# Graph attention layer with a routed expert layer: node stage in another order with early loads, first stage with one statistics pass

## What was changed

- First stage: the statistics of a group are taken once; both reciprocal roots come from the one variance in one GpSimd instruction, and both normalised copies are made from x. The transposes of the next group are issued before the last tile's projection of this one, into one of two buffers. The shift of the bias is computed after the first tile's projection. The edge preparation is cut into eight parts, one after each of the groups 1 to 8; the packed edges are stored after group 10, and the edge loads wait for the projections' weights.
- Edge to node: the loads of the first two node groups are issued in the last slot of the edge stage, and the experts' weights are loaded by SyncE, one load in each node turn.
- Node stage: each transpose is separated from the matmuls that read it by other matmuls; VectorE takes the second sum first and the next group's attention rows last; the last two groups have two tiles each instead of three and one.
- End of the node stage: the pads are written from three queues as soon as the counts are known, ahead of the wait for the scatters; the list of the experts' turns is computed by four wide instructions instead of 21 narrow ones.

The rest of the edge stage and of the expert stage is as before. The core of the diff:

```diff
+        xT_st = [xT, hots[:, 0:GT * D].rearrange("p (k n) -> p k n", k=2)]
+        w_in = hots[:, GT * D:GT * D + 6 * D].rearrange("p (k n) -> p k n", k=2)
+        shift_cols = hots[:, GT * D + 6 * D:GT * D + 6 * D + 2 * P].rearrange("p (k n) -> p k n", k=2)
...
         def tiles_in(g):
-            return min(NT, TILES - g * NT)
+            return NT if g < NG - 2 else (TILES - (NG - 2) * NT) // 2
+
+        def tile_at(g):
+            return sum(tiles_in(j) for j in range(g))
+
+        def group_tiles(g):
+            return min(GT, TILES - g * GT)
...
+            for g in range(GROUPS + 1):
+                h0_out(g, group_tiles(g))
+                if g < GROUPS:
+                    x_tiles(xb, g + 1, group_tiles(g + 1), x_ld)
+                if g >= 1:
+                    qkv_out(g - 1, GT)
...
                 def slot(k, r, i):
+                    if not runs(k):
+                        sp.wait_ge(acc_out, 16 * (NCH - 3))
+                        sp.wait_ge(efT_ps, NCH)
+                        sp.wait_ge(ep_ps, NCH)
+                        node_in(0)
+                        node_in(1)
                     if runs(k + 1):
                         window_in(k + 1, 0)
...
-            node_in(0)
-            node_in(1)
+            def weights_in(n):
+                e = n // 2
+                if n % 2 == 0:
+                    sp.dma_start(m1_sb[:, e, :, :], M1[e, :, :].rearrange("(k p) n -> p k n", p=P)).then_inc(w_ld, 16)
+                else:
+                    sp.dma_start(m2_sb[:, e, :, :], M2[e, :, :].rearrange("(c p) n -> p c n", p=P)).then_inc(w_ld, 16)
+
             for g in range(NG):
                 if g + 2 < NG:
                     node_in(g + 2)
                 node_out(g)
+                if g < 2 * NE:
+                    weights_in(g)
+            assert NG >= 2 * NE
...
+            sp.wait_ge(pads_known, 1)
+            for e in range(3):
+                r0 = sp.value_load(pad_i[0:1, e:e + 1], min_val=0, max_val=NE * CAP - MT)
+                sp.dma_start(xs_rows[bass.ds(r0, MT), :].rearrange("(p t) d -> p (t d)", p=P), blank).then_inc(pads_out, 16)
+            sp.dma_start(xs_rows[NE * CAP:NE * CAP + MT, :].rearrange("(p t) d -> p (t d)", p=P), blank).then_inc(pads_out, 16)
...
+            pool.wait_ge(pads_known, 1)
+            for e in range(6, NE):
+                r0 = pool.value_load(pad_i[0:1, e:e + 1], min_val=0, max_val=NE * CAP - MT)
+                pool.dma_start(xs_rows[bass.ds(r0, MT), :].rearrange("(p t) d -> p (t d)", p=P), blank).then_inc(last_pads, 16)
...
             act.wait_ge(pool_const, 10)
+            act.wait_ge(shift_ready, 1)
...
+                rows_across(g)
+                if g == PACKED:
+                    act.wait_ge(pack_ready, 1)
+                    act.dma_start(epack[:, :].rearrange("(p r) f -> p r f", p=P), pk).then_inc(pack_stored, 16)
+                    act.dma_start(dst16[:].rearrange("(p r) -> p r", p=P), d16).then_inc(pack_stored, 16)
 
...
             for g in range(-1, NG + 1):
                 if node_turn(g):
...
+                    hidden(g, range(GC - 2))
                 if node_turn(g + 1):
                     across(attn_T, tiles_in(g + 1), t0_ps, t0_done, g + 2)
+                if node_turn(g):
+                    hidden(g, range(GC - 2, GC))
                 if node_turn(g - 1):
                     across(x3_T, tiles_in(g - 1), t2_ps, t2_done, g)
-
+                if node_turn(g + 1):
+                    across(x1_T, tiles_in(g + 1), t1_ps, t1_done, g + 2)
+
+            act.wait_ge(pads_known, 1)
+            for e in range(3, 6):
+                r0 = act.value_load(pad_i[0:1, e:e + 1], min_val=0, max_val=NE * CAP - MT)
+                act.dma_start(xs_rows[bass.ds(r0, MT), :].rearrange("(p t) d -> p (t d)", p=P), blank).then_inc(pads_out, 16)
             act.wait_ge(turns_known, 1)
             act.dma_start(mb2_b, mb2.rearrange("e d -> (e d)").partition_broadcast(P)).then_inc(mb2_ld, 16)
...
+            def rows_across(g):
+                pe.wait_ge(xn_ready, g + 1)
+                if g >= 1:
+                    pe.wait_ge(xT_ready, g)
+                transposes(xn, group_tiles(g), 0).then_inc(xT_ps, 1)
+
+            def projections(g, t):
+                n = g * GT + t
+                pe.wait_ge(xT_ready, g + 1)
+                if n >= 2:
+                    pe.wait_ge(qkv_ready, n - 1)
+                o_ = (2 + 2 * (t % 2)) * 512
+                for c0, c1 in ((0, 512), (512, 3 * D)):
+                    for k in range(2):
+                        last = nc.tensor.matmul(ps[:, o_ + c0:o_ + c1], xT_st[g % 2][:, k, t * P:(t + 1) * P], w_in[:, k, c0:c1],
+                                                start=k == 0, stop=k == 1)
+                last.then_inc(qkv_ps, 1)
+
+            rows_across(0)
+            pe.wait_ge(w_scaled, 1)
+            projections(0, 0)
             pe.wait_ge(shift_ready, 1)
...
+            for g in range(GROUPS):
+                for t in range(1 if g == 0 else 0, GT - 1):
+                    projections(g, t)
+                rows_across(g + 1)
+                projections(g, GT - 1)
+                if g == FIRSTS:
+                    pe.wait_ge(first_ready, 1)
+                    nc.tensor.matmul(bank(6)[:, 0:NCH], ones[0:NCH, :], first_diag[:, :], start=True, stop=True)
+                    for f in range(3):
+                        last = nc.tensor.matmul(bank(7)[0:1, f * P:f * P + NCH], first[:, f:f + 1], ident[0:NCH, 0:NCH], start=True, stop=True)
+                    last.then_inc(first_ps, 1)
+            projections(GROUPS, 0)
...
+                nc.tensor.matmul(at, ones[:, :], seen[:, 0:n, :].rearrange("p t e -> p (t e)"), start=False, stop=True).then_inc(rank_ps, 1)
+
+            attended_across(0)
+            projection(0)
+            first_across(0)
+            for g in range(NG):
+                n = tiles_in(g)
+                hidden(g, range(2))
+                if g >= 2:
+                    ranks(g - 2)
+                hidden(g, range(2, GC - 2))
+                if g + 1 < NG:
+                    attended_across(g + 1)
+                hidden(g, range(GC - 2, GC))
+                if g >= 1:
+                    second_across(g - 1)
+                if g + 1 < NG:
+                    projection(g + 1)
+                if g >= 1:
+                    router(g - 1)
+                pe.wait_ge(h_ready, (g + 1) * GC)
+                for t in range(n - 1):
+                    outputs(g, t, range(GC))
+                outputs(g, n - 1, range(GC // 2))
+                if g + 1 < NG:
+                    first_across(g + 1)
+                outputs(g, n - 1, range(GC // 2, GC)).then_inc(f_ps, 1)
+            ranks(NG - 2)
+            second_across(NG - 1)
+            router(NG - 1)
+            ranks(NG - 1)
 
...
-            def norm(src_t, nt):
-
+            def rows_stats(g):
+                nt = group_tiles(g)
+                dve.wait_ge(x_ld, 16 * (g + 1))
                 for t in range(nt):
-                    step(nc.vector.bn_stats(st[:, t, :], src_t[:, t, :]))
+                    step(nc.vector.bn_stats(st[:, t, :], xb[:, t, :]))
                 steps.wait(hold=True)
                 for t in range(nt):
                     step(nc.vector.bn_aggr(mv[:, t, :], st[:, t, :]))
                 steps.wait()
-                norms.step(nc.vector.tensor_scalar(ve[:, 0:nt], mv[:, 0:nt, 1], EPS, None, ALU.add))
+                step(nc.vector.tensor_scalar(ve[:, 0:nt], mv[:, 0:nt, 1], EPS, None, ALU.add))
+                steps.wait()
+                norms.step(nc.vector.tensor_scalar(ve[:, nt:2 * nt], mv[:, 0:nt, 1], 1.0 + EPS, EPS * EPS, ALU.mult, ALU.add))
+
+            def rows_normed(g):
+                nt = group_tiles(g)
                 dve.wait_ge(rstd_ready, norms.base + norms.n)
-
-            def scale_rows(dst_t, src_t, nt, signal=None):
+                if g >= 1:
+                    dve.wait_ge(xT_ps, g)
                 for t in range(nt):
-                    ins = nc.vector.tensor_scalar(dst_t[:, t, :], src_t[:, t, :], mv[:, t, 0:1], rs[:, t:t + 1], ALU.subtract, ALU.mult)
-                    if signal and t == nt - 1:
-                        ins.then_inc(signal, 1)
-                    else:
-                        step(ins)
-                steps.wait()
-
-            def affine(t_, nt, ln, signal=None):
-                link(nc.vector.tensor_tensor(t_[:, 0:nt, :], t_[:, 0:nt, :], ln[:, 0:1, :].to_broadcast([P, nt, D]), ALU.mult))
-                ins = nc.vector.tensor_tensor(t_[:, 0:nt, :], t_[:, 0:nt, :], ln[:, 1:2, :].to_broadcast([P, nt, D]), ALU.add)
-                if signal:
-                    ins.then_inc(signal, 1)
-                else:
-                    link(ins)
-
-
-            def rows_normed(g, nt):
-                dve.wait_ge(x_ld, 16 * (g + 1))
-                norm(xb, nt)
-                if not (isinstance(g, int) and g == 0):
```

(127 more changed lines are left out.)

274 lines of the change are left out of this document (96 added, 178 removed).

## What the kernel has to compute

```python
h0 = layernorm(x)                                   # no gain
xn = layernorm(h0) * ln1_g + ln1_b
q, k, v = xn @ Wq + bq, xn @ Wk + bk, xn @ Wv + bv  # 8 heads of 32
ep = edge_attr @ We + be
s = sum(q[dst] * (k[src] + ep), over a head) * DH**-0.5 * edge_weight
a = softmax of s over the edges of each dst node
attn_out = segment_sum(a * v[src], dst) @ Wo + bo
h1 = h0 + alpha * attn_out
h2 = h1 + beta * (gelu((layernorm(h1) * ln2_g + ln2_b) @ W1 + b1) @ W2 + b2)
x2 = x + h2
x3 = layernorm(layernorm(x2)) * gamma + beta_m
w, e = softmax and indices of the top 2 of x3 @ Wr + br        # 8 experts
out = x2 + sum over the 2: w * (gelu(x3 @ M1[e] + mb1[e]) @ M2[e] + mb2[e])
```

## Baseline

| what | value |
|---|---|
| median of 3 runs (lowest to highest) | 2431.56 us (2429.93 to 2432.61) |
| the profiled execution's own time, its span | 2430.44 us, 2428.7 us |
| busy share of the span: PE, DVE, ACT, POOL | 84%, 72%, 46%, 47% |
| mean granted TensorE clock | 0.939 |
| PE busy in 70 to 170 us (first stage) | 87.9 of 100 us, clock 1.00 |
| PE and DVE busy in 250 to 1370 us (edge stage) | 955.8 and 1076.3 of 1120 us |
| PE busy in 1370 to 1420 us (edge to node) | 16.3 of 50 us, clock 0.66 |
| PE and DVE busy in 1560 to 1900 us (node stage) | 310.7 and 201.4 of 340 us, clock 0.99 |
| PE busy in 1900 to 1960 us (end of the node stage) | 34.3 of 60 us, clock 0.77 |
| PE busy in 1960 to 2430 us (mostly expert stage) | 415.2 of 470 us |

### Its profile

How to read it: one execution, slowest core, us unless ns; L and a number is a source line. 1 busy time by engine, 2 the same in 40 slices (tenths; PEclk the granted TensorE clock), 3 DMA queues, 4 the chain that set the end, 5 groups by cost and what they waited for, 6 DMA issues and landing times.

```text
span 2428.7 us, 35725 instructions
## 1 busy us (share of the span) xinstructions
PE 2033.7 (84%) x9433; PEld 1633.4 (67%) x9433; DVE 1750.9 (72%) x3142; ACT 1112.9 (46%) x2116; POOL 1152.9 (47%) x1126
## 2 busy tenths in 40 slices
PE   4886888888888888888888659999999749999994
PEld 2554667777777777677767536666666638888884
DVE  5774999999999999999999725555555534444442
ACT  0002677777767777777777412222222113333331
POOL 1113776666666666666766001222222324444442
PEclk7998899999999999999999869999999969999997
DMA  6665888888888888888888252222222134444445
GB/s 193 215 204 204 280 283 263 251 264 259 257 267 252 267 263 256 263 252 258 263 259 268 69 180 66 79 79 79 80 79 66 42 99 72 70 71 79 71 71 141
DMA packets 243603, 427.18 MB, mean 176 GB/s; under 512 B 45167, under 2 KB 151560, under 8 KB 243129
## 3 DMA queue, kind: packets, MB, share of 16 engines
q0 software_dynamic: 86496, 241.66, 34.9%
q1 hardware_dynamic: 148696, 169.81, 22.2%
q10 hardware_dynamic: 8321, 14.63, 1.8%
HBM read 346.04 MB, written 86.34 MB: 178 GB/s over the span
## 4 chain that ended last, share of the span: by engine, by line
PE 46%; DVE 30%; issue 16%; POOL 2%; ACT 2%; DMA 1%; ACTq 1%; DVEq 0%; SPq 0%; POOLq 0%
PE ps L1199 8%; PE ps L1209 8%; PE ps L1066 8%; PE ps L1171 7%; DVE arena L1461 7%; PE ps L1146 7%; DVE S L1465 7%; DVE arena L1500 5%; DVE arena L1452 5%; PE ps L1156 2%; ACT hots L927 2%; DVE Mm L1493 2%; PE ps L965 1%; PE ps L1164 1%; PE ps L1189 1%
## 5 line engine op out<-in xcount | busy, mean ns | idle before, releaser
L734 POOL DMA_INDIRECT arena<-kv_rows,epk x816 | 786.1, 963 | 360.0 <-issue 241.9
L1099 PE MATMUL ps<-arena,hots 128*128 128x264 f32 x1632 | 422.8, 417 | 111.1 <-issue 105.6
L1099 PEld LDWEIGHTS ps<-arena,hots 128*128 128x128 f32 x1632 | 327.8, 206 | 182.9 <-issue 124.2
L1066 PE MATMUL ps<-q_win,hots 128*128 128x256 f32 x1632 | 393.7, 396 | 0.0
L1066 PEld LDWEIGHTS ps<-q_win,hots 128*128 128x128 f32 x1632 | 314.4, 198 | 49.1 <-issue 3.5
L770 POOL DMA_INDIRECT sum_rows<-arena,to_node x112 | 193.9, 1731 | 254.0 <-DVE arena L1758 202.7
L694 POOL TENSOR_TENSOR rs<-ve,half 128x3 f32<-128x3 f32 (+2 forms) x60 | 54.1, 901 | 546.3 <-DVE ve L1573 379.5
L868 ACT ACTIVATE far_e<-iota,negrel 128x128 bf16<-128x128 f32 x816 | 248.8, 390 | 0.0
L1452 DVE TENSOR_TENSOR arena<-arena,ps 128x2048 f32<-128x2048 f32 x102 | 232.1, 2275 | 22.4 <-DMA arena<-kv_rows,epk 19.9
L1461 DVE TENSOR_TENSOR arena<-arena,ps 128x1024 f32<-128x1024 f32 x204 | 240.2, 1215 | 6.1 <-PE ps L1066 6.1
L1465 DVE TENSOR_REDUCE S<-arena 128x64 f32<-128x2048 f32 x102 | 233.0, 2284 | 1.8
(11 more groups left out here) (212 smaller groups left out, 2732.5 us busy)
## 6 DMA issues: line engine op xcount, KB each, us to landing
efb<-in_edge_attr SPq DMA_DIRECT2D x102, 256.0 KB, 4.5
dst_row<-dst SPq DMA_DIRECT2D x102, 256.0 KB, 4.6
arena<-xs_rows SPq DMA_DIRECT2D x56, 260.0 KB, 3.3
acc_rows<-osb SPq DMA_DIRECT2D x102, 132.0 KB
arena<-kv_rows,epk POOLq DMA_INDIRECT x816, 4.4
q_win<-q_rows SPq DMA_DIRECT2D x102, 128.0 KB
kv_rows<-early SPq DMA_DIRECT2D x49, 256.0 KB, 2.3
arena<-in_L_ffn_W ACTq DMA_DIRECT2D x16, 512.0 KB, 10.3
```

The lines of the kernel that those rows point to most:

```text
L734: pool.indirect_dma_start(kv[2 * r + u][:, j, :], None, kv_rows[:, :], bass.IndirectOffsetOnAxis(ap=epk[:, r, u, j, 0:1].bitcast(i32), axi ...
L1066: last = nc.tensor.matmul(bank(Q_BANK + 2 * n, 2)[:, j * D:(j + 1) * D], hot_n[u][:, n * (CH // 2) + j, :], q_win[:, u, :], start=True, st ...
L1099: last = nc.tensor.matmul(bank(SEG_BANK)[:, 0:ACC], hot_e[u][:, j, :], kv[2 * r + u][:, j, 0:ACC], start=j == 0, stop=j == CH - 1)
```

## Measured

| | before | after |
|---|---|---|
| median (lowest to highest), us | 2431.26 (2429.93 to 2432.61) | 2375.47 (2372.43 to 2377.26) |
| span of the profiled execution, us | 2428.7 | 2375.8 |
| mean granted TensorE clock | 0.939 | 0.948 |
| PE, DVE busy share | 84%, 72% | 85%, 73% |
| chain that ended last: share put down to DMA | 1% | 4% |

What follows compares the result with a forecast made beforehand. TensorE, or its wait, was taken to set the pace in each changed place. 25 + 25 + 42 + 20 = 112 us gave about 2320 us; with a little for new VectorE waits, 2323 us, range 2300 to 2350.

Steps and rivals of the forecast that it cites:

- 25 us in the first stage: First stage, to the q, k, v projections: earlier start, shorter edge preparation and hidden copies, less something for stores, gain 25 us.
- 25 us between edge and node stage: Edge to node: ScalarE's weight loads, 25.2 us of issuing before its first copy, move away with rows loaded early, gaining 25 us.
- 42 us in the node turns: Node turns: hiding three copies of 0.8 us each cuts a turn from 30.4 to some 27.8 us, 42 us over 16 turns.
- 20 us at the end of the node stage: End of node stage: 14.3 us of pads go and TensorE's wait before the last group shrinks, 20 us in all.
- The first projection starts 9 us earlier.: First stage: without the bias shift and second statistics pass ahead of it, the first projection, at 28.5 us, starts about 9 us earlier.
- Hidden copies give 14 us.: First stage: transposing ahead hides a wait of about 1.18 us for ScalarE's copy in each of some twelve groups, 14 us.
- Of 16.4 us for the edge preparation, 10 remain.: First stage: of 16.4 us between two groups' projections, mostly edge preparation on VectorE, 10 us remain once cut in parts.
- Something is lost to the stores.: First stage: an unspecified loss to the stores of q, k and v, allowed for in taking 25 us.
- a turn of 37 us: Node turns, strongest way to end slower: VectorE's longer chain sets some 37 us, costing 106 us, about 2467 us; slower 0.02.

## Afterwards

### Why the forecast missed its size

The change made the kernel faster, 2431.3 to 2375.5 us, but by 56 us instead of the 108 forecast (2323 us, with 2300 as the low and 2350 as the high bound). The forecast added 25 us in the first stage, 25 us between edge and node stage, 42 us in the node turns and 20 us at the end of the node stage. The first of the four terms had the wrong sign.

**Main cause of what was measured.** All but the first stage became 98 us faster, and the first stage 42 us slower: with the old first stage put back and the rest of the change kept, the kernel took 2333.6 us. In the new first stage VectorE waits 73.3 us for the stores of k and v (3.0 us before). A buffer for q, k and v comes free only when the store of two tiles earlier has landed, and two things changed around that. The first tile's bias now comes ahead of the next group's normalised copies, while SyncE still waits for h0, one of these copies, before it stores that tile: its rows wait 4.6 us for the issue, 0.6 us before. And the second statistics pass, which used to lie between the second tile's bias and the third's, is gone, so VectorE wants the buffer sooner. With four buffers instead of two, and every order as it was, the kernel took 2336.9 us, 39 us less, and VectorE waited for no such store. In the traces the time from the first to the last projection of q, k and v was 179.2 us before, 215.1 us after the change and 176.3 us with four buffers.

**First stage, +25 us forecast, -43 us measured.** Four steps of it:

- *The first projection starts 9 us earlier.* It started 7.5 us later (36.0 against 28.5 us). The forecast followed VectorE and TensorE and left out ScalarE's program order: its first copy stands behind all the edge loads, which the change holds back until the weights are scaled and the bias shift is prepared. Issued at once, they let the projection start at 21.7 us, 6.7 us earlier than before the change, and the kernel took 2364.7 us, 11 us less. The line that held back the loads was in the diff.
- *Hidden copies give 14 us.* The mechanism held: TensorE waits for no copy after the first. But the time did not come out of the stage, since each group then waited longer for a store.
- *Of 16.4 us for the edge preparation, 10 remain.* The 16.4 us in one piece are gone, but with the stores out of the way TensorE still waited 24.1 us for VectorE's biases: 7.5 us once, beside the store of the packed edges, and the rest in waits of 0.2 to 2.3 us, at the parts of the edge preparation and at the normalised copies ahead of the second tile's bias. Before the change all its waits between first and last projection came to 28.9 us, so copies and edge preparation together gave 5 us with four buffers, where 14 + 6 were forecast, and the bias shift's matmuls (2.7 us), which used to come before the first projection, now lie behind it. How much of the rest is the edge preparation's was not separated. Over eight groups in the middle of the stage a group took 13.6 us there, 13.3 us before the change and 16.9 us in the change itself.
- *Something is lost to the stores.* This was the term that failed: the sum left some 4 us for it (9 + 6 + 14 less 25), worked out from no row, and VectorE's waits for stores went from 3.0 to 73.3 us. That they were only 3.0 us before rested on VectorE's old order: two biases, 4.6 us of statistics and normalisation (119.2 to 123.9 us in the trace), two biases. The store of the first tile's k and v was issued at 119.6 us and landed 4.3 us later, just as the third tile's bias began at 123.9 us. The pass that the change removes was the time in which the stores landed. With it gone, VectorE stood still between the second tile's bias, which ended at 119.5 us, and the third's, which the store released at 125.2 us. Beside its waits TensorE also ran slower: from the first to the last projection its granted clock was 0.92 and it was busy for 159.8 us, with four buffers 0.96 and 152.0 us.

The Trainium skill, page "DMA: Bandwidth & Descriptors", section "Queues, rings and completion order", says that on each DMA engine descriptors are consumed in ring order. By that rule a store issued after a store of h0 and a load of x, 512 KB each, stands behind them; the traces agree: in the kernel with the first tile's store issued ahead of the two, a store of k and v ahead of them (issued at 109.5 us) landed after 2.2 us and one behind them (115.1 us) after 4.4 us. But the place in the queue alone was not the cause: it was the same before the change, and that reordering gained 13 us of the 42, as the second tile's store then held the fourth tile.

**Between edge and node stage, 25 us forecast.** From the end of the edge stage to the first matmul of the feed-forward part it took 41.2 us before and 13.7 us after: 27.5 us. Reading the 25.2 us in which ScalarE only issued loads as removable was right.

**Node turns and the end of the node stage, 42 + 20 us forecast.** Together they gave 69 us. A turn took 27.0 us instead of 30.4, where 27.8 was forecast, an estimated 54 us over 16 turns. The three hidden copies are 2.6 us of a turn, as forecast; the matmuls that used to stand directly behind a copy also took less: the output projection 2.6 instead of 2.9 us, the router's 1.2 instead of 1.5 us, the hidden layer's 10.4 instead of 10.6 us. VectorE's new order held nothing, so the way in which the kernel would have become slower, a turn of 37 us, did not come. At the end, the pads were expected to leave the path with all of their 14.3 us; the time from the last scatter's issue to the first load of sorted rows fell by only 7.3 us, from 21.9 to 14.6 us. The pads no longer follow the scatters, but the last scatter, with the pads written beside it, landed 11.2 us after its issue instead of 7.5 us, and the later of the two pads that GpSimd issues behind it landed another 2.6 us later. That the pads are what delays the scatter was not tried apart. With 54 of the 69 us in the turns, 15 are left for the end and the last groups, where 20 were forecast: that the two terms together came near their sum is partly luck, as one was too small and the other too large. The edge stage (1183.4 and 1183.5 us) and the expert stage (449.2 and 449.6 us) stayed, as forecast.

**What stays open.** With four buffers and the loads at once the kernel took 2323.9 us. That this is the figure forecast for the change as it stood is chance: the first stage then ended 9.7 us earlier than before the change, not 25, and the rest gained 98 us, not 87. The remainder was not tried apart: the burst of the packed edges' store, the parts of the edge preparation, the statistics ahead of the first bias, and the single GpSimd power of eight columns (1.6 us against 1.0 us for four) all lie in or ahead of VectorE's work there. Nor was it tried to let SyncE store the first two tiles ahead of h0, or to leave the second statistics pass in place, so the shares of the later issue and of the shorter time between the biases in the 42 us are not known apart.

### What to carry to other kernels

Before work is taken off an engine, list which transfers land during that work. A ring of two buffers is enough only while the time between two uses of a buffer is longer than issue delay plus landing. Here, from the first tile's rows being ready to the next use of their buffer there were 5.9 us before, and issue and landing took as long; after the change VectorE wanted the buffer after 4.6 us and had to wait for 10.3. A wait of 3 us can become one of 73 us when only the rhythm changes. For each store, read in the queue's own program what it must wait for and what is issued ahead of it, and for each engine that also issues transfers, whether a copy on the path stands behind them. When a change has several parts in different stages, cut both traces at the same points of the program; the sum of 56 us hid a gain of 98 and a loss of 42.

### What the runs showed of the hardware

- The issue of a transfer can hold its engine for long: the first load of We by ScalarE, issued behind twelve others, took 8.99 us to issue (4.90 us in the kernel before), where its neighbours took 0.3 to 0.9 us. It varies: in the other two traces with these loads held back it was 6.4 and 7.1 us, in the other four with them at once 4.7 to 5.9 us. Between edge and node stage sixteen loads of 512 KB took 25.3 us to issue.
- The store of the packed edges (3136 KB) landed 11.2 us after its issue (8.9 us in the kernel before, where it went out at 56.1 us), and the stores of k and v issued beside it held VectorE for 13.3 us, the longest of its 13 waits; with four buffers the same burst held it through the load of x instead (8.3 us), and TensorE for 7.5 us.
- The last scatter of a node group's rows landed 11.2 us after its issue with nine pads of 260 KB written from three queues around it, and 7.5 us where the pads waited for it.
- A GpSimd power of 128x8 elements took 1.64 us and one of 128x4 took 1.01 us, so one call for both roots of a group costs 0.4 us less than two calls, and the first of the two roots comes 0.6 us later than it would from a call of its own.
